# Graph layer: attention terms, exponentials and one-hot tables read by VectorE from PSUM instead of SBUF

**Trace summary.** One profiled execution on the slowest core, in us unless ns is written; L12 is line 12 of the kernel. 1 busy time (PEld: TensorE's weight loads), 2 busy tenths in 40 slices (PEclk: granted clock), 3 DMA queues, 4 the chain that ended last, 5 costly groups with the idle time before them and its releaser, 6 DMA issues.

```text
span 1372.4 us, 39268 instructions
## 1 busy us (share of the span) xinstructions
PE 1036.1 (75%) x15166; PEld 790.9 (58%) x15186; DVE 1085.8 (79%) x2515; ACT 504.5 (37%) x915; POOL 808.4 (59%) x728
## 2 busy tenths in 40 slices
PE   5999999646867667676586448988987888886576
PEld 2444444335756556565465437767866767764465
DVE  6888887766877868678686778899998999887772
ACT  4322222145657556565573222222222222222220
POOL 1000000177768777676766777777777777777720
PEclk9999999878889879798897879999999999988888
DMA  7322221299989998798987999999999999999930
GB/s 239 101 96 92 92 92 55 77 366 319 348 285 326 331 336 313 266 342 283 346 315 266 371 327 358 374 381 367 371 370 385 389 374 371 363 382 344 365 139 26
DMA packets 120145, 389.08 MB, mean 284 GB/s; under 512 B 22877, under 2 KB 26973, under 8 KB 120080
## 3 DMA queue, kind: packets, MB, share of 16 engines
q0 software_dynamic: 101616, 332.67, 66.6%
q1 hardware_dynamic: 18464, 55.52, 11.2%
HBM read 403.63 MB, written 24.75 MB: 312 GB/s over the span
## 4 chain that ended last, share of the span: by engine, by line
DVE 42%; PE 24%; DMA 13%; issue 12%; ACT 6%; POOL 1%; DVEq 1%; ACTq 0%; POOLq 0%
DMA rows<-zrows,idxr 13%; PE acc L1484 10%; PE acc L1510 6%; DVE work L836 6%; PE acc L1402 4%; DVE work L790 4%; DVE er_e L794 4%; ACT work L1292 4%; PE tb L1402 3%; DVE stats L549 2%; DVE work L593 2%; DVE hT_lo L585 2%; DVE rs L565 2%; DVE work L772 2%; DVE work L775 2%
## 5 line engine op out<-in xcount | busy, mean ns | idle before, releaser
L509 POOL DMA_INDIRECT rows<-zrows,idxr x704 | 799.7, 1136 | 441.2 <-DMA zrows<-osum 196.4
L1510 PE MATMUL acc<-rows,work 128*32 128x257 bf16 (+1 forms) x11264 | 361.7, 291 | 131.3 <-DVE work L836 127.7
L1510 PEld LDWEIGHTS acc<-rows,work 128*32 128x32 bf16 x11264 | 318.0, 103 | 182.5 <-DVE work L836 99.8
L1484 PE MATMUL acc<-work 128*128 128x256 f32 x576 | 173.6, 470 | 113.6 <-DVE work L775 97.2
L1484 PEld LDWEIGHTS acc<-work 128*128 128x128 f32 x576 | 137.1, 242 | 149.7 <-DVE work L775 101.8
L1234 ACT ACTIVATE prob_e<-logit 128x36 f32<-128x36 f32 x79 | 18.3, 231 | 539.0 <-DVE logit L820 539.0
L836 DVE TENSOR_TENSOR work<-work,prob_b 128x768 bf16<-128x768 bf16 x235 | 212.6, 959 | 4.3 <-DVE prob_b L830 0.2
L1402 PE MATMUL acc<-rows,hT_hi 128*128 128x512 bf16 x620 | 190.1, 386 | 12.4 <-DVE er_t L593 5.1
L790 DVE TENSOR_TENSOR work<-work,er_b 128x1152 f32<-128x1152 bf16 x79 | 107.3, 1358 | 68.8 <-ACT er_b L1262 64.7
L1244 ACT ACTIVATE osum<-acc,rden 32x256 f32<-32x256 f32 x316 | 147.0, 465 | 19.2 <-DVE rden L847 11.4
L1292 ACT ACTIVATE work<-iota_w,w_code 128x256 f32<-128x256 f16 x288 | 118.6, 495 | 45.4 <-PE acc L1484 45.1
(11 more groups left out here) (162 smaller groups left out, 1218.8 us busy)
## 6 DMA issues: line engine op xcount, KB each, us to landing
xt<-in_x SPq DMA_DIRECT2D x29, 512.0 KB, 3.7
rows<-zrows,idxr POOLq DMA_INDIRECT x704
zrows<-osum SPq DMA_DIRECT2D x19, 516.0 KB, 2.9
out<-yo SPq DMA_DIRECT2D x11, 512.0 KB
yo<-in_x SPq DMA_DIRECT2D x9, 512.0 KB
rows<-in_L_gnn_W SPq DMA_DIRECT2D x8, 512.0 KB, 8.7
x_d<-xt SPq DMA_DIRECT2D x8, 512.0 KB, 5.7
xd<-x_d SPq DMA_DIRECT2D x8, 512.0 KB
```

Of the source, the lines that this page charges most:

```text
L509: pool.indirect_dma_start(rows[:, sl, c, :], None, zrows[:, :], bass.IndirectOffsetOnAxis(ap=idxr[:, sl, c:c + 1], axis=0), bounds_check=l ...
L1484: ins = mm(acc[0][:, HIGH * s:HIGH * (s + 1)], lows[:, c, :], codes[:, c, :], start=(c == 0), stop=(c == C - 1))
L1510: ins = mm(at[SUB * h:SUB * (h + 1), 0:n], spread[sl][:, c, 2 * h + t, :], z[:, z0:z0 + n], start=(c == start and t == 0 and lo == 0), sto ...
```

**Old kernel.**

| what | value |
|---|---|
| median of three runs | 1375.8 us (1374.26 to 1381.9) |
| the profiled execution's own time | 1374.27 us |
| its span in the trace | 1372.4 us |
| VectorE (DVE) busy | 1085.8 us, 79% |
| TensorE (PE) busy | 1036.1 us, 75% |
| GpSimd (POOL) busy | 808.4 us, 59% |
| ScalarE (ACT) busy | 504.5 us, 37% |
| gathers issued by GpSimd | 704, 332.67 MB |
| chain that ended last | DVE 42%, PE 24%, DMA 13%, issue 12%, ACT 6% |

**Reference program.**

```python
h = jnp.maximum(_layernorm(x), 0.0)
z = jnp.einsum('ni,hif->nhf', h, W)                  # 4 heads, 1024 -> 256
el = jnp.einsum('nhf,hf->nh', z, a_l)
er = jnp.einsum('nhf,hf->nh', z, a_r)
e = jax.nn.leaky_relu(el[src] + er[dst], 0.2)
m = jax.ops.segment_max(e, dst, num_segments=N)
ex = jnp.exp(e - m[dst])
alpha = ex / jax.ops.segment_sum(ex, dst, num_segments=N)[dst]
x = x + jax.ops.segment_sum(alpha[:, :, None] * z[src], dst, num_segments=N).reshape(N, 1024)

h = jnp.maximum(_layernorm(x), 0.0)
Wd = jnp.zeros((1024, 1024)).at[src, dst].add(edge_weight)   # edge_index = (row, col) = (src, dst)
x = x + h @ Wd.T + bias
```

**Patch.** VectorE's wide products get one operand from PSUM. The term er is read where the matmul left it (`small`), without ScalarE's copy, and TensorE writes it for the next block ahead of the last window of a block, once VectorE has finished with the block's own. ScalarE writes the exponentials to PSUM with a stride of two, and VectorE writes their fp32 remainders into the places between; the product reads both in fp32 from there, where it had read bf16 pairs from SBUF. Column numbers and edge weights are copied once into the same PSUM bank and read there by the one-hot comparisons and by the edge-weight product.

```diff
-        prob_e = sb("prob_e", [P, C, HEADS])
-        prob_b = sb("prob_b", [P, C, 2 * HEADS], BF16)
+        prob_b = sb("prob_b", [P, C, HEADS], BF16)
...
+        TABLES = 2 * C * HEADS
+        prob_p = turn[:, 0:TABLES].rearrange("p (c h t) -> p c h t", c=C, h=HEADS)
+        prob_x = turn[:, 0:TABLES].rearrange("p (c x) -> p c x", c=C)
+        places_p = turn[:, TABLES:TABLES + LOW]
+        EDGE0 = TABLES + LOW
+        er_p = small[:, :].rearrange("p (h s d) -> p h s d", h=HEADS, s=SPB)
... build_lows (VectorE)
-                    lows, iota_w[:, None, 0:LOW].to_broadcast([P, C, LOW]),
+                    lows, places_p.unsqueeze(1).to_broadcast([P, C, LOW]),
...
-                    lows, lows, w_edge[:, bass.ds(q * C, C)].unsqueeze(2).to_broadcast([P, C, LOW]), ALU.mult
+                    lows, lows, turn[:, bass.ds(q * C + EDGE0, C)].unsqueeze(2).to_broadcast([P, C, LOW]), ALU.mult
... prepare (VectorE)
-                    half, iota_d[:, None, :].to_broadcast([P, C, SUB]),
+                    half, places_p[:, 0:SUB].unsqueeze(1).to_broadcast([P, C, SUB]),
...
-                v.wait_ge(er_loaded, use)
+                v.wait_ge(er_spread, use)
...
-                    er_b[:, :, s, :].unsqueeze(1).to_broadcast([P, C, HEADS, SUB]), ALU.mult).then_inc(er_used, 1)
+                    er_p[:, :, s, :].unsqueeze(1).to_broadcast([P, C, HEADS, SUB]), ALU.mult).then_inc(er_used, 1)
... weigh (VectorE)
-                step.link(nc.vector.tensor_copy(pairs_of[:, :, :, 0], prob_e[:, :, :]))
-                step.link(nc.vector.tensor_tensor(pairs_of[:, :, :, 1], prob_e[:, :, :], pairs_of[:, :, :, 0],
+                step.link(nc.vector.tensor_copy(prob_b[:, :, :], prob_p[:, :, :, 0]))
+                step.link(nc.vector.tensor_tensor(prob_p[:, :, :, 1], prob_p[:, :, :, 0], prob_b[:, :, :],
                                                   ALU.subtract))
...
-                        prob_b[:, cs, :].unsqueeze(3).to_broadcast([P, GCH, 2 * HEADS, SUB]), ALU.mult
+                        prob_x[:, cs, :].unsqueeze(3).to_broadcast([P, GCH, 2 * HEADS, SUB]), ALU.mult
... ScalarE
-                nc.scalar.activation(prob_e[:, :, :], logit[:, :, :], ACT.Exp).then_inc(exp_done, 1)
+                nc.scalar.activation(prob_p[:, :, :, 0], logit[:, :, :], ACT.Exp).then_inc(exp_done, 1)
...
-                    if s == 3:
-                        take_er(b + 1)
...
-                take_er(0)
+                act.wait_ge(windows_taken, 3)
+                nc.scalar.copy(turn[:, EDGE0:EDGE0 + NWSUB * C], w_edge[:, :])
+                nc.scalar.copy(places_p, iota_w[:, 0:LOW]).then_inc(tables_ready, 1)
... spread_er (TensorE)
-                if not isinstance(b, int) or b > 0:
+                if general:
                     pe.wait_ge(er_loaded, b)
+                elif not isinstance(b, int) or b > 0:
+                    pe.wait_ge(er_used, SPB * b)
... build_block and attend_block (TensorE)
+                    if s == SPB - 1:
+                        spread_er(b + 1)
                     attend(SPB * b + s, s, first)
...
-                    if s == 1:
-                        spread_er(b + 1)
```

More of the change, by code:

```diff
@@ L256, in gnn_kernel @@
         places_ready = sem("places_ready")
+        tables_ready = sem("tables_ready")
         lows_ready = sem("lows_ready")
@@ L826, in weigh @@
                 q = SPB * b + s
-                pairs_of = prob_b[:, :, :].rearrange("p c (h t) -> p c h t", t=2)
                 v.wait_ge(exp_done, q + 1)
-                step.link(nc.vector.tensor_copy(pairs_of[:, :, :, 0], prob_e[:, :, :]))
-                step.link(nc.vector.tensor_tensor(pairs_of[:, :, :, 1], prob_e[:, :, :], pairs_of[:, :, :, 0],
+                step.link(nc.vector.tensor_copy(prob_b[:, :, :], prob_p[:, :, :, 0]))
+                step.link(nc.vector.tensor_tensor(prob_p[:, :, :, 1], prob_p[:, :, :, 0], prob_b[:, :, :],
                                                   ALU.subtract))
@@ L1087, in _ @@
                 diag_er(0)
+                v.wait_ge(tables_ready, 1)
                 prepare(0, 0, 1)
@@ L1256, in general_take @@
                 ins.then_inc(acc_taken, 1)
-            def take_er(b):
-                act.wait_ge(er_spread, b + 1)
-                if not isinstance(b, int) or b > 0:
-                    act.wait_ge(er_used, SPB * b)
-                nc.scalar.copy(er_b[:, :, :, :].rearrange("p h s d -> p (h s d)"), small[:, :]).then_inc(er_loaded, 1)
             def finish_h(k, n, turns=None):
@@ L1521, in spread_max, with spread_er @@
                 mm(turn[:, P:2 * P], ones[:, :], diag, start=True, stop=True).then_inc(max_spread, 1)
-            def spread_er(b):
+            def spread_er(b, general=False):
                 pe.wait_ge(er_diag_ready, b + 1)
-                if not isinstance(b, int) or b > 0:
+                if general:
                     pe.wait_ge(er_loaded, b)
+                elif not isinstance(b, int) or b > 0:
+                    pe.wait_ge(er_used, SPB * b)
                 mm(small[:, :], ones[:, :], er_diag.rearrange("p h d -> p (h d)"), start=True, stop=True
@@ L1565, in attend_block @@
                         finish_product(0, n - 1, 2 * s + 1)
-                    if s == 1 and not last:
-                        spread_er(b + 1)
                     if s == 2:
@@ L1599, in general_block @@
             def general_block(b):
-                spread_er(b)
+                spread_er(b, general=not isinstance(b, int))
                 pe.wait_ge(er_loaded, b + 1)
@@ L1644, in _ @@
                 for s in range(SPB):
+                    if s == SPB - 1:
+                        spread_er(LATER + 1)
                     attend(SPB * LATER + s, s)
@@ L1647, in _ @@
                         turn_wblock(LATER - 1)
-                    if s == 1:
-                        spread_er(LATER + 1)
                 pe.wait_ge(w1_hi_ready, 2 * WBLOCKS)
```

**Predicted.** The prediction saw GpSimd's gathers, VectorE and the DMA engines close to their limit where the change acts; about 35 us over the build and 20 us later, together 55 us, gave 1320 us, range 1283 to 1352 us.

**Outcome.** The kernel now needs 5.4% less time.

The changed kernel takes 1303.62 us (median of four runs, 1302.09 to 1304.83) beside 1377.06 us for the kernel before (median of four): a ratio of 0.9463, with a 95% interval of 0.9432 to 0.9493, about 73 us less. The profiled execution has a span of 1302.9 us.

A forecast was written before the change was run, and what follows sets the result against it.

The forecast's parts named there:

- Gathers are held up by products of two SBUF operands, and products with one operand from PSUM hold up none: Gathers beyond 0.99 us wait on VectorE's two-SBUF-operand products: excess 32 us of 260 in the build stretch, 23 of 300 later.
- The products get no shorter: VectorE's products: PSUM 0.65 us for 512 elements, SBUF 1.36 us for 1152, nearly the same time for an element.
- The two gains of the build stage overlap: From 350 to 610 us: gathers 32 us, copy waits 30.8 us, overlapping; 30 us of 260, about 35 over the build.
- Later the DMA engines at 99% pass on 20 us: After the build: freed gathers would give 47 us over some 620 us, but DMA at 99% lets only 20 count.
- TensorE's wait for the term falls where it waits anyway: TensorE's earlier wait for the term falls where it waits for VectorE anyway; no size given.
- Slower by a longer chain from exponential to product: Reading PSUM three ways lengthens each window's chain by 0.3 us; 79 windows give 24 us, 1400 us; slower 0.04.

**Why the time fell, and where the forecast was right and wrong.**

Two costs took turns at setting the pace of the stage that builds the weight matrix, and the change removed both. The first was VectorE's wait for ScalarE's copy of the attention term: ScalarE reached the copy only behind the code tables of the window, and VectorE waited 53.2 us for it between 300 and 690 us, up to 8.9 us at a time. The second was that GpSimd's gathers were held up by VectorE's products of two SBUF operands: 1.136 us in the mean, 1.022 us after. Removed one at a time they did not add up to the change. With the copy only made earlier and every operand left in SBUF the kernel took 1348.65 us beside 1374.97 us, 26 us less; with the copy left and the other operands read from PSUM it took 1365.3 us, 10 us less, though in that kernel the term's product still held up gathers. Together they gave 73 us. With the term read from PSUM without a copy, but the other tables in SBUF, it took 1335.44 us; moving those tables to PSUM too gave the last 32 us.

In the build stage alone (from the second window to the 34th, 456.9 us in the kernel before) the copy made early gave 26 us, the operands with the copy left gave -2 us, and the change 56 us. VectorE's waits there show why. Before, it waited 62.2 us for the copy and 12.5 us for gathered rows. With the copy early the wait for rows rose to 61.6 us, and the slower gathers and the gaps between them filled GpSimd's whole time, 360 us of 360 between 300 and 660 us. With the copy left and the gathers faster, the wait for the copy was 72.1 us, and the faster gathers only ended in longer waits of GpSimd. In the changed kernel 4.0 us of waiting for rows were left, and 17.1 us for TensorE's spread of the term, the matmul that writes it to PSUM.

- **Gathers are held up by products of two SBUF operands, and products with one operand from PSUM hold up none.** Right. 219 of 704 gathers were longer than 1.05 us before, and each of them began within a VectorE product of two SBUF operands and ended 0.86 to 0.89 us after that product. After the change 42 were, all within products whose operands still lie both in SBUF; of the 321 gathers that began within a product moved to PSUM, one was longer, and it began within a product of two SBUF operands too, as the two overlap. With the same tables and the same instructions, but the tables in SBUF, 180 were longer, and the time was 1335.44 us. The Trainium skill, page "SBUF — State Buffer", section "Who interferes with whom", states that a VectorE instruction with two SBUF inputs contends with a GpSimd instruction that reads SBUF; the trace agrees, with up to 1.17 us added to such a gather. Which of a gather's own accesses is held up is not shown.
- **The products get no shorter.** Right: 948 ns for 768 elements, 959 ns before, and 1354 ns for the 1152 of the term's product, 1358 ns before. The bf16 pairs given up for fp32 cost nothing, as the product of bf16 pairs had run at the pace of the others already: from its 768 elements to the 1152 of the term's product the time rose by 399 ns, 1.04 ns for each element. The Trainium skill, page "VectorE: DVE Perf Modes", section "The perf-mode tier table", puts a product of two tensors with an operand in PSUM at its slowest mode, as it does one of two fp32 operands in SBUF; the trace agrees, with 1354 ns from PSUM and 1359 ns from SBUF for the 1152 elements of the edge-weight product.
- **The two gains of the build stage overlap: 30 us of the 260 between 350 and 610 us, about 35 us over the build.** The 30 us were near. The 18 windows that took 255.6 us in that stretch took 228.6 us after, 27 us less. The 35 us are the term that was mis-sized: the stage became 55.6 us shorter. At 30 us in 260 the 457 us of the stage give 53 us, and even a build that ended at 700 us would give 47 us. The reason, an overlap, was right only in part. The two costs of that stretch, about 31 us each, did not add up; but neither was worth 30 us by itself. In those 18 windows the copy made early gave 12 us and the operands with the copy left gave -3 us. Each cost hid the other, and both had to go.
- **Later the DMA engines at 99% pass on 20 us.** The sum was 7 us too high, since the three stages behind the build (12 windows, then 20 with both layers at work, then the last 13) gave 7.1, -3.9 and 9.8 us, 13 in all. In the first and the last of the three the gathers were the cause: with the tables in SBUF these stages took 154.6 and 163.3 us, nearly as long as before (156.2 and 165.0 us), and 149.1 and 155.2 us in the changed kernel. For the middle one the reason was wrong. Before, GpSimd had no time to spare there (196.8 us of gathers and 0.30 us behind each of 179 make 250.5 of 251.0 us); after, it had 14.6 us to spare, but VectorE waited 9.8 us for the spread. With both layers at work VectorE's own order bounds that stage now, and not the DMA engines: a kernel in which TensorE issues the spread earlier moved 384 GB/s there instead of 376, at a DMA share of 1.01 instead of 1.00, and took 246.4 us for the stage instead of 254.9.
- **TensorE's wait for the term falls where it waits anyway.** Wrong in what it left out. The spread, issued ahead of the last window of a block, stood behind the matrix or second-layer products of the window before, and VectorE waited 33.7 us for it. With the spread moved ahead of those products, the kernel took 1283.01 us, 20.6 us less.
- **Slower by a longer chain from exponential to product.** It did not come: the exponential took 203 ns into PSUM beside 231 ns into SBUF, and the subtraction of the halves 203 ns beside 204.

The forecast time, 1320 us, was 16 us above the measured one; the 20 us too few for the build account for more than that, and 7 us too many later take a part back. Part of the nearness is luck: the two errors have opposite signs, and the forecast had no term for the 33.7 us of new waiting.

**What to carry to other kernels.**

Where a gather's instruction comes in two lengths, lay the long ones beside the other engines' rows: if each ends a fixed time after another engine's instruction, look at that instruction's operands. Here moving one of two to PSUM freed the gathers at no cost in VectorE's time. Two costs that lie on rival paths of the same loop may each be worth little alone: look, for each, at what would wait next once it is gone. When a gain is read from one stretch, carry it over to the whole stage by the stage's length, and check where the stage ends. When a copy is removed, the reader waits for whatever made the copy's source, so put that producer ahead of long work in its engine's order.

**What the runs showed of the hardware.**

A DMA share of 1.00 was no ceiling: from there the same kernel, with one instruction moved, went from 376 to 384 GB/s, at a share of 1.01. No gather was held up by more than one product, although three follow each other without a gap: each long gather of the kernel before ended 0.86 to 0.89 us after the product in which it began, and the longest took 2.16 us, 1.17 us above the undisturbed 0.99 us, where the longest product takes about 1.4 us. ScalarE's exponential of 128 by 36 elements was 28 ns shorter into PSUM, with a stride of two, than into SBUF without one (203 and 231 ns); into SBUF with that stride it took 236 ns.
